# Sparse two-layer graph attention on 8 cores: row tiles sorted one by one, lanes scored where gathered, segmented scans for the softmax

### What is the reference?

```python
def reference(x, adj, W, a, x2, v):            # x (4096, 512), adj (4096, 4096) 0/1, 0.2% ones
    # layer 0: graph attention, 8 heads of 64
    h = relu(layernorm(x))
    hp = einsum('nd,hdf->hnf', h, W)
    e = leaky_relu(f_src[:, :, None] + f_dst[:, None, :], 0.2)   # f_* = hp . a[:, :64], hp . a[:, 64:]
    att = softmax(where(adj > 0, e, -9e15))
    x = x + elu(einsum('hij,hjf->hif', att, hp))                 # heads side by side
    # layer 1: the same mask, queries from x, given keys x2 and values v
    q = relu(layernorm(x)) per head / 8
    x = x + softmax(where(adj > 0, q @ k.T, -9e15)) @ v
    return x
```

### What was edited?

A rewrite of the sparse part; the dense fallback, which does not run for these inputs, stays.

- The tiles of 128 rows are scanned, sorted and dealt one by one, into 9 groups each (14 or 15 rows, 36 groups as before). Tile 0 and 1 are sorted ahead of the loop, tile 2 in the first pass, tile 3 in the second.
- The mask is single-buffered, and the first `adj` tile is the first load. 
- Score weights `w·a` come from 16 matmuls with a transposed copy of w, handed over by the host. Each gathered lane tile is transposed and scored by four matmuls with 8 columns; ten such (nine groups and the rows themselves) for a row tile.
- The softmax works on one tile [72 heads and groups x 128 lanes] for all nine groups, by scans along the lanes that are cut at the rows' borders.
- Layer 1 follows one tile behind with the scores, and two behind with the sums.
- relu(layernorm(x)) is summed on TensorE, by matmuls with a 32-column block of 1/4096, most of it ahead of the loop and in its first pass; v is summed on VectorE in passes 1 to 3.
- `x` gathers use one buffer per group, refilled when the group has been aggregated; `kv` gathers use 14 buffers and are paced.

```diff
-B = 16
-G = 36
-QG = 4
-LAG = 3
-RING = 3
-CH = 2
+GS = 9
+NB = [14] * 7 + [15, 15]
+TRIO = 3
+CH = 4
+XA = 4
+KR = 14
+AHEAD = 3
...
-                def scores0(q):
...
-                    for c in range(ND):
-                        last = pe.matmul(sc0, wrep[:, 1, c].rearrange("p b h -> p (b h)"), hT[:, c, :], start=False,
-                                         stop=c == ND - 1)
+                def score_lane(s, k):
...
+                    for c in range(ND):
+                        last = pe.matmul(score_bank(s)[:, k * H:(k + 1) * H], hT[:, n % 2, c, :], wa[:, c, kind], start=c == 0,
+                                         stop=c == ND - 1)
...
+                def sum_tiles(tiles, first, last_one, signal):
+                    for t, tile in enumerate(tiles):
+                        for c in range(ND):
+                            last = pe.matmul(acc[c * 32:(c + 1) * 32, 0:P], share32[:], tile[:, c * P:(c + 1) * P],
+                                             start=first and t == 0, stop=last_one and t == CH - 1,
+                                             tile_position=(0, c * 32), skip_group_check=True)
...
+                def scores1(s):
...
+                    for g in range(GS):
+                        pe.matmul(bank, selg[:, g, :], sm[:, g, :], start=g == 0, stop=False)
...
-                pool.wait_ge(rows_ready, 1)
-                gather_rows(0)
-                gather_x(0)
-                gather_rows(1)
-                gather_x(1)
-                gather_kv(0)
-                gather_x(2)
-                for s in range(2, NSET):
-                    gather_rows(s)
-                gather_kv(1)
-                gather_kv(2)
+                def gather_kv(s, g):
+                    n = s * GS + g
...
+                    if n >= AHEAD:
+                        pool.wait_ge(*kv_landed(n - AHEAD))
+                    pool.indirect_dma_start(kv_rows(n), None, kv, bass.IndirectOffsetOnAxis(idx[:, s, g:g + 1], 0)
+                                            ).then_inc(kv_landed(n)[0], 16)
...
+                for s in range(RT):
+                    gather_rows(s)
+                    pool.wait_ge(idx_done, s + 1)
+                    for g in range(GS):
+                        gather_x(s, g)
+                    if s == 1:
+                        pool.wait_ge(x_used, NCHUNK)
+                        pool.wait_ge(done["wa"], 1)
+                        pool.wait_ge(mask_done, 2)
+                    for n in ((), range(KR), (), range(KR, KR + GS))[s]:
+                        gather_kv(n // GS, n % GS)
...
+                def segment_max(e, s, scores):
+
+                    link(dve.tensor_tensor_scan(e[:, 1, :], cut[:, s, 0, :], scores, -BIG, ALU.add, ALU.max))
+                    link(dve.tensor_tensor_scan(e[:, 2, ::-1], cut[:, s, 1, ::-1], e[:, 1, ::-1], -BIG, ALU.add, ALU.max))
+
+                def segment_share(e, s, layer):
+
+                    dve.wait_ge(exp_done[layer], s + 1)
+                    link(dve.tensor_tensor_scan(e[:, 2, :], keep[:, s, 0, :], e[:, 1, :], 0.0, ALU.mult, ALU.add))
+                    link(dve.tensor_tensor_scan(e[:, 0, ::-1], keep[:, s, 1, ::-1], e[:, 2, ::-1], 0.0, ALU.mult, ALU.max))
+                    link(dve.reciprocal(e[:, 2, :], e[:, 0, :]))
+                    dve.tensor_tensor(e[:, 0, :], e[:, 1, :], e[:, 2, :], ALU.mult).then_inc(att_done[layer], 1)
```

The order of the loop after, for TensorE (`p` is the row tile of layer 0, `s1` and `s2` the tiles of layer 1, one and two behind):

```diff
+                for p in range(RT):
+                    s1, s2, sort = p - 1, p - 2, p + 2
...
+                    for g in range(GS):
+                        sum0(p, g)
...
+                        if p == 0 and g % 2:
+                            sum_h(4 + g // 2)
...
+                    project(p)
...
+                    transpose_o0(p)
...
+                    for g in range(GS):
+                        if has1:
+                            transpose_k(s1, g)
+                            if g:
+                                product(s1, g - 1)
...
+                        if more and g < 5:
+                            lane_step(p + 1, 2 * g)
+                            lane_step(p + 1, 2 * g + 1)
...
+                        if g == 6 and more:
+                            scores0(p + 1)
...
+                    if more:
+                        back(0, p + 1)
...
+                    transpose_queries(p)
+                    if has1:
+                        scores1(s1)
```

More of the change, by code:

```diff
@@ L19 @@
 U32 = mybir.dt.uint32
+U16 = mybir.dt.uint16
 ALU = mybir.AluOpType
@@ L86, in starts @@
[L86 to L100, removed]
-        at += n
-    return at
-NCONST = _fields()
+REC = 2 * S + 2
+EDGE = S + 1
@@ new lines, with piece_of, _table @@
+SPREAD = 64
+GS = 9
+NB = [14] * 7 + [15, 15]
+P0 = [sum(NB[:g]) for g in range(GS)]
+B = 16
+GH = GS * H
+TRIO = 3
+NTRIO = GS // TRIO
+PIECES = ((0, 3), (3, 7), (7, 9))
+NU = GS + 1
+CH = 4
+NCHUNK = NT // CH
+XA = 4
+KR = 14
+XA_SLOT, WT_SLOT = 6, 4
+IN_XL = 32
+AHEAD = 3
+VALUES_AT = ((1, 1), (1, 2), (2, 0), (2, 1), (2, 2), (3, 0), (3, 1), (3, 2))
+def piece_of(g):
+    return [n for n, (lo, hi) in enumerate(PIECES) if lo <= g < hi][0]
+def _table(fields):
+    at, table = 0, {}
+    for name, n in fields:
+        table[name] = (at, n)
+        at += n
+    return table, at
@@ L111, in load_exp_and_ln, with build @@
                                                  engine=act.engine))
[L114 to L145, removed]
+def build(nc, x, kv, xo, adj, w, wt, acol, consts, bconsts, base, out):
     with ExitStack() as ctx:
@@ L202, in sparse @@
[L202 to L210, removed]
@@ L221, in sparse @@
[L221 to L232, removed]
@@ new lines, in sparse @@
+        rest = sb("rest", [P, NS * TOP])
+        found = sb("found", [P, RT, S + 1])
+        has = sb("has", [P, S])
+        count = sb("count", [P, 1])
+        flagged = sb("flagged", [P, 2 * RT], BF16)
+        hot = sb("hot", [P, NDEG], BF16)
+        keyi = sb("keyi", [P, S], I32)
+        hilo = sb("hilo", [P, 2, S], I32)
+        rec = sb("rec", [P, REC], BF16)
+        nil = sb("nil", [P, NDEG])
+        upto = sb("upto", [P, NDEG])
+        rank = sb("rank", [P, 1])
+        onehot = sb("onehot", [P, P], BF16)
@@ new lines, in sparse @@
+        raw = sb("raw", [P, REC])
+        cnt_bf = sb("cnt_bf", [P, 1], BF16)
+        ed = sb("ed", [P, EDGE])
+        end = sb("end", [P, 1])
+        row_in = sb("row_in", [P, RT], I32)
+        node_in = sb("node_in", [P, RT], I32)
+        none = sb("none", [P, RT])
+        below = sb("below", [P, P])
+        owner = sb("owner", [P, RT, P])
+        owner_bf = sb("owner_bf", [P, RT, P], BF16)
+        tail = sb("tail", [P, RT, P], BF16)
+        edges_bf = sb("edges_bf", [P, 2, P], BF16)
@@ new lines, in sparse @@
+        spread = sb("spread", [P, GS, EDGE])
+        slot = sb("slot", [P, GS])
+        hit = sb("hit", [P, GS, S])
+        idx_f = sb("idx_f", [P, GS])
+        idx = sb("idx", [P, RT, GS], I32)
+        ownT = sb("ownT", [P, RT, P])
+        cut = sb("cut", [GH, RT, 2, P], BF16)
+        keep = sb("keep", [GH, RT, 2, P], BF16)
+        msk = sb("msk", [P, 3, GS, P], BF16)
+        xs = sb("xs", [P, RT, D])
+        fd72 = sb("fd72", [P, GS, H])
+        fs72 = sb("fs72", [P, GS, H])
+        e0 = sb("e0", [GH, 3, P])
@@ new lines, in sparse @@
+        x_in = [sem(f"x_in{b}") for b in range(XA)]
+        va_in = [sem(f"va_in{b}") for b in range(2)]
+        xs_in = [sem(f"xs_in{s}") for s in range(RT)]
+        x_lane = [sem(f"x_lane{g}") for g in range(GS)]
+        lane_stats = sem("lane_stats")
+        lane_rstd = sem("lane_rstd")
+        lane_nb = sem("lane_nb")
+        lane_h = sem("lane_h")
+        lane_scored = sem("lane_scored")
+        kv_in = [sem(f"kv_in{r}") for r in range(KR + RT * GS - IN_XL)]
+        y_out = sem("y_out")
@@ L411, in sparse @@
-        with nc.Block() as block:
+        row_stats = sem("row_stats")
+        row_rstd = sem("row_rstd")
+        row_nb = sem("row_nb")
+        row_h = sem("row_h")
+        sc_done = sem("sc_done")
+        sums_done = sem("sums_done")
+        acc_done = sem("acc_done")
+        sum_kept = sem("sum_kept")
+        va_used = sem("va_used")
+        mean_v_done = sem("mean_v_done")
+        y_done = sem("y_done")
+        done = {kind: sem(f"ps_{kind}") for kind in (
+            "l", "k", "q", "o0", "ot", "o1", "rk", "so", "of", "ed", "mk", "rp", "e0", "t0", "e1", "t1", "pj", "mt",
+            "mh", "mv", "wa", "fl")}
@@ L529, in _ @@
+                for n in range(KR + GS, RT * GS):
+                    gather_kv(n // GS, n % GS)
+                for s in range(RT):
+                    store(s)
+                pool.wait_ge(y_out, 16 * RT)
             @block.vector
@@ new lines, in shift1, with weights @@
+                def shift1(s):
+                    dve.wait_ge(done["e1"], s + 1)
+                    if s:
+                        dve.wait_ge(done["t1"], s)
+                    bank = tr.bank(("e1", s))[0:GH, 0:P]
```

(288 more changed lines are left out.)

1827 lines of the change are left out of this document (764 added, 1063 removed).

### What does the profiler show before the change?

One profiled execution on the slowest core, in us unless ns is written; L12 is line 12 of the kernel. 1 busy time (PEld: TensorE's weight loads), 2 busy tenths in 40 slices (PEclk: granted clock), 3 DMA queues, 4 the chain that ended last, 5 costly groups with the idle time before them and its releaser, 6 DMA issues.

```text
span 412.3 us, 6690 instructions; the slowest of 8 cores (378.7 to 412.3 us)
## 1 busy us (share of the span) xinstructions
PE 228.6 (55%) x1907; PEld 170.7 (41%) x1907; DVE 227.0 (55%) x582; ACT 209.2 (51%) x564; POOL 178.1 (43%) x148
## 2 busy tenths in 40 slices
PE   0000014311537585975968867678788799776600
PEld 0000013300227372944747546357565567544500
DVE  0389866400487586767656867468773524133420
ACT  1466921300256656685647886476864424446200
POOL 6403635775008384844644836656355402000010
PEclk9999999999976878789869989969989989669865
DMA  8999004899403627361575573764440601400000
GB/s 228 324 330 329 27 1 116 209 264 305 150 1 105 202 77 231 94 213 46 156 238 172 166 248 102 213 219 107 153 154 14 211 4 39 167 23 2 2 36 6
DMA packets 19002, 58.60 MB, mean 142 GB/s; under 512 B 1996, under 2 KB 1996, under 8 KB 18448
## 3 DMA queue, kind: packets, MB, share of 16 engines
q0 software_dynamic: 8864, 30.68, 23.6%
q1 hardware_dynamic: 10096, 27.44, 21.8%
HBM read 57.06 MB, written 1.31 MB: 142 GB/s over the span
## 4 chain that ended last, share of the span: by engine, by line
PE 33%; issue 19%; DVE 18%; ACT 15%; DMA 5%; another core or an unknown queue 4%; DVEq 1%; ACTq 0%; POOL 0%; SPq 0%; POOLq 0%
PE psum L1192 8%; PE psum L1270 7%; PE psum L1285 5%; DMA ring<-in_adj 4%; PE psum L1298 4%; PE psum L1345 2%; ACT p L1058 2%; ACT xa L1089 2%; ACT ring L1001 2%; DVE nm L747 2%; ACT kT L953 2%; DVE aggT L579 1%; PE psum L1373 1%; DVE hT L408 1%
## 5 line engine op out<-in xcount | busy, mean ns | idle before, releaser
L1192 PE MATMUL psum<-cst,ring 128*128 128x128 f32 x288 | 56.3, 340 | 44.2 <-issue 19.3
L493 POOL TENSOR_TENSOR x_sum<-x_sum,xa 128x1024 f32<-128x1024 f32 x16 | 37.7, 2354 | 81.4 <-ACT xa L1089 81.4
L1192 PEld LDWEIGHTS psum<-cst,ring 128*128 128x128 f32 x288 | 40.5, 174 | 58.4 <-issue 57.9
L484 POOL DMA_INDIRECT ring<-in_kv,idx x36 | 34.3, 953 | 45.3 <-PE psum L1325 31.8
L1270 PE MATMUL psum<-a,ring 128*128 128x128 f32 x288 | 40.9, 304 | 16.0 <-DVE a L715 9.3
L1270 PEld LDWEIGHTS psum<-a,ring 128*128 128x128 f32 x288 | 38.3, 215 | 18.9 <-issue 18.7
L475 POOL DMA_INDIRECT ring<-in_x,idx x36 | 34.9, 968 | 12.6 <-issue 8.1
L497 POOL TENSOR_TENSOR v_sum<-v_sum,va 128x1024 f32<-128x1024 f32 x16 | 37.8, 2360 | 0.0
L1285 PE MATMUL psum<-hT,wrep 128*128 128x512 f32 x72 | 34.2, 619 | 0.0
L408 DVE COPY hT<-psum 128x512 f32<-128x512 f32 x18 | 12.4, 690 | 33.6 <-issue 15.5
L953 ACT ACTIVATE kT<-psum 128x512 f32<-128x512 f32 x36 | 20.7, 595 | 17.2 <-PE psum L1192 12.1
(11 more groups left out here) (186 smaller groups left out, 507.3 us busy)
## 6 DMA issues: line engine op xcount, KB each, us to landing
ring<-in_adj SPq DMA_DIRECT2D x4, 2048.0 KB, 16.7
xa<-in_x SPq DMA_DIRECT2D x16, 512.0 KB, 3.8
va<-in_kv SPq DMA_DIRECT2D x16, 512.0 KB, 4.2
w_sb<-in_w SPq DMA_DIRECT2D x1, 1024.0 KB, 17.7
cst<-in_consts SPq DMA_DIRECT2D x1, 681.0 KB, 4.7
ring<-in_x,idx POOLq DMA_INDIRECT x36
ring<-in_kv,idx POOLq DMA_INDIRECT x36
v_sum<-in_a SPq DMA_DIRECT2D x1, 512.0 KB, 18.6
```

Source lines behind the costliest of these rows:

```text
L484: pool.indirect_dma_start(kvr[:, q % RING, g].rearrange("p k d -> p (k d)"), None, kv, bass.IndirectOffsetOnAxis(at, 0)).then_inc(kv_in[q ...
L493: pool.tensor_tensor(x_sum[:], x_sum[:], xa[:, c % 2], ALU.add).then_inc(x_added, 1)
L1192: last = pe.transpose(bank[:, c * P:(c + 1) * P], of(c), ident)
```

### What were the times without the change?

| | |
|---|---|
| time, median of 3 runs | 416.93 us (414.61 to 417.07) |
| profiled execution, slowest core (3), span | 412.3 us |
| spans of cores 0 to 3 | 406.1, 410.7, 401.9, 412.3 us |
| spans of cores 4 to 7 | 379.0, 378.7, 382.8, 381.5 us |
| granted TensorE clock, median of cores 0 to 3 and of 4 to 7 | 0.877, 0.888 |
| PE, DVE, ACT, POOL busy | 55%, 55%, 51%, 43% |
| chain of waits, 78.27 to 106.5 us | 15.39 us issue, 0.69 us of VectorE, 12.08 us another core or an unknown queue |
| DMA engines of core 3, 76 to 110 us | the gathers' queue takes 87.6% of their time, no other queue |
| L453 and L970, score weights (a with w) | POOL 10.1 us, ACT 15.3 + 11.9 us, before 65 us |
| L493, L497, the sums of x and v on GpSimd | 37.7 + 37.8 us |
| L1345, layer-1 products | 288 matmuls of 32 rows by 128 columns, 16.7 us |

### What did the forecast say?

No engine was taken as full; work passes in order between PE, ACT and DVE. 97 us before the first aggregation, 62, 55, 60 and 45 for four row tiles and 37 of tail sum to 356 us, 8 in 10 between 325 and 390.

### Faster or slower?

Slower: a run takes 11.1% more time than it did.

| | before | after |
|---|---|---|
| median of 5 runs | 416.93 us (412.96 to 421.62) | 461.1 us (459.81 to 464.78) |
| ratio, 95% interval | | 1.111 (1.097 to 1.124) |
| span of the slowest core, profiled | 412.3 us (core 3) | 458.2 us (core 5) |
| PE, DVE, ACT, POOL busy, slowest core | 229, 227, 209, 178 us | 293, 199, 178, 80 us |
| granted TensorE clock, median of cores 0 to 3 and of 4 to 7 | 0.877, 0.888 | 0.762, 0.734 |

The kernel is 11% slower, 44 us. All engines but one have less to do; PE has 65 us more, and its granted clock has fallen.

What follows compares the result with a forecast made beforehand.

Steps and rivals of the forecast that it cites:

- Scoring costs about 28 us, from a weight load near 174 ns: Scoring of gathered lanes on PE: L1285 (34.2 us) becomes 160 narrow matmuls, each with a weight load near 174 ns, about 28 us.
- The rest of PE's work keeps its price: PE's other work: not stated in the prediction, whose sum has no term for a lower granted clock.
- GpSimd's sums go to PE (8 us) and VectorE (17 us), inside idle shares: GpSimd's 75.5 us of sums become 128 quarter-width PE matmuls, about 8 us, and about 17 us of DVE, inside idle shares.
- Ninety-seven us before the first aggregation: Front of the kernel: 97 us, with one scan and sort before the first gather and ten lanes before scores, about 10 us.
- 62 + 55 + 60 us for the first three passes, and 82 for the last and the tail: Row-tile loop: PE and handoffs of 62, 55, 60 and 45 us for the four row tiles, then 37 us of tail.
- The stall at the front goes with pacing: Slowest core's front, 78 to 107 us: a stall of about 28 us goes if pacing value gathers keeps the queues open.
- GpSimd is freed, and the softmax gets cheaper: GpSimd's 75.5 us of sums move away; the softmax, nine times a layer, becomes four short segmented passes a layer.
- The way in which it could end slower: Whole-tile stages expose their handoffs in series and the front stall returns on one die: 425 us; chance of slower 0.05.

### Why was the prediction wrong?

The prediction was 356 us (325 to 390), with a chance of 0.05 for slower. The kernel took 461.1 us, against 416.9 before. The largest of the causes that were shown is the scoring of the gathered lanes on TensorE (PE): 160 float32 matmuls with only 8 moving columns, on the path, in stages at half the clock. They took 65.6 us, and the transposes beside them paid the half clock too. Streaming 128 columns in each of these matmuls, the surplus thrown away, brought the kernel from 461.1 to 432.1 us; leaving out three of every four brought it to 425.3 us. The other two causes are sums that were moved off GpSimd: half of the node mean (23 us) and the sums of v (19 us).

Point by point:

- *Scoring costs about 28 us, from a weight load near 174 ns.* This is the step that failed most: it took 65.6 us of PE. The 174 ns were the mean of the transposes' loads in the kernel before. Each float32 matmul here leaves two records with a weight load each, so there are 320, not 160. At the full clock a record took 99 ns, which would make 32 us for all of them (an estimate, 320 x 99 ns): near the 28 us, but by luck, as a count too low by half met a price too high. Most of them ran at a granted clock of 0.50, where a record took 189 ns. The kernel before does the same scores with the score vector stationary and 512 moving columns in 34.2 us; whether that order of the operands would have kept the clock up in the new kernel was not tried. The Trainium skill, "TensorE: Matmul & The Clock Gate", section "LDWEIGHTS (loading the stationary operand)", says that a load's time goes by the columns of the stationary operand. The trace agrees in the direction: the mean load took 121 ns with 32 stationary columns (the layer-1 products) and 246 ns with 128 (the aggregation), and the scoring took 65.6 us with 8 moving columns and 66.0 us with 32, both with 128 stationary. By the formula of that section an estimate for 128 columns is about 107 ns; the spacings measured here, 189 ns at a clock of 0.50 and 99 ns at 1.00, decide.
- *The rest of PE's work keeps its price.* This step was never said, but the sum stood on it, and it put the clock's cost at nothing. The stretches it took prices from, 200 to 300 us of the kernel before, had a granted clock of 0.90 and 0.92. In the new stages in which the lanes are transposed and scored the granted clock was 0.50 to 0.56, with PE busy 97% and more. The mean of a core fell from some 0.88 to some 0.75, and PE's busy time was 293 us where 229 had been. With 128 moving columns these stages had 0.84 to 0.86, and the lane transposes fell from 38.9 to 27.2 us, though nothing of them was changed.
- *GpSimd's sums go to PE (8 us) and VectorE (17 us), inside idle shares.* Wrong, and worth some 42 us. The sums of relu(layernorm(x)) took 15.5 us of PE, not 8: the 288 of the row that the price came from were the records of 144 matmuls. The larger part is where they stand. Half of them stand between the aggregations of the first row tile, each behind ScalarE's normalising: these aggregations took 38 us instead of 14, and without that half the kernel took 438.5 us. The sums of v stand in VectorE's order in front of work that the end waits for, and in the last pass they waited 11.2 us for their load, which was issued only when the sum before it was done: without them the kernel took 442.3 us. Idle time of an engine is no room if the new work stands in its order ahead of work that others wait for.
- *Ninety-seven us before the first aggregation.* It began at 105 us, 8 later. The ten lanes ahead of the first scores, put at 10 us, took 24 (64 to 88 us).
- *62 + 55 + 60 us for the first three passes, and 82 for the last and the tail.* By the aggregations' starts (105, 201, 276 and 357 us) they took 96, 75, 81 and 102 us. All four were too short; the first holds the node mean and the last the wait for v.
- *The stall at the front goes with pacing.* The stall went: on the slowest core the first aggregation began at 126.3 us before and at 105.1 after, 21 us earlier, and the chain after has no stall of 28 us, only 4.2 us of issue at 46 us. That it was the pacing was not tried. But the stall had been on one die only: before, the first aggregation began at 121.6 to 127.5 us on cores 0 to 3 and at 100.0 to 101.8 on cores 4 to 7; after, at 100.7 to 105.1 on all eight. The die without the stall took 380.2 us before (median of its cores), and after the dies took 443.0 and 455.9. So the slowest core's 44 us understate what the rest of the change costs: from the first aggregation to the end the slowest core took 286 us before and 353 after.
- *GpSimd is freed, and the softmax gets cheaper.* Right as work: GpSimd 80 us instead of 178, VectorE 199 instead of 227, ScalarE 178 instead of 209. None of the three was the limit.
- *The way in which it could end slower* was said to be serial handoffs and a stall, at 425 us. One run bears on handoffs: with three scoring matmuls of four gone, PE lost 54 us of work and the kernel 36.

With 128 moving columns and both kinds of sums out at once the kernel took 385.0 us, 76 less than the changed kernel and 30 us under the kernel before in the same session (415.2 us). So the reorganised softmax and sorting may well have been a gain under these costs, as the prediction had it, but this is not shown, as the 385 us also leave out work that the kernel before does. Where the last 29 us to 356 lie was not tried.

### What carries over to other kernels?

Price a matmul by its stationary load as well as by its moving columns, count the records of a float32 matmul (two here), and take the price at the clock of the stage it will run in; a stage of TensorE that is 97% busy can still be at half the clock. When the busy time of an unchanged line grows, look first for the granted clock in its stretch. And before work is moved to an "idle" engine, write down what stands behind it in that engine's order, above all if it waits for a load.

### What did the runs show of the hardware?

- The same 8-column float32 matmul took 189 ns a record at a granted clock of 0.50 and 99 ns at 1.00, in one trace; with 128 columns it took 214 and 111 ns.
- With 16 times the moving columns the scoring matmuls took less time in all, 47.9 us instead of 65.6, because the granted clock of their stretches went from 0.50 to 0.56 up to 0.84 to 0.86. With 4 times the columns neither the time nor the clock moved.
- The clock's column reads 1.00 before its first change and can't be trusted there. On core 5 of the changed kernel the lane stretch at 64 to 88 us reads 1.00, but eight records of the scoring took 1.51 us in it, just as at 0.50 in 161 to 185 us. A core whose change came early, core 0, reads 0.50 in the same stage with PE as busy:

```profile
60.00:80.00 20.00, 19.26 (x94) 18.92 (x95) 8.43 (x34) 10.33 (x20) 0.95 (x1) 0.50 0.14 55
```
